# Front of a two-block network kernel in one block, gate weights repeated by bf16 products, and the first attention by two pairs of heads

## The edit

`constants`, `norm_stage`, `top2_steps` and `ffn0_stage` are replaced by one block, `front_stage`, whose loops are unrolled. x is loaded in four pieces, each with a semaphore of its own; the weights of the expert layer are asked for behind them. The gate takes the two best logits without a softmax: their weights are 1 / (1 + e) and e / (1 + e), with e the exponential of the gap. A gate weight is held as a sum of three bf16 parts (`pw`); a bf16 product with the identity turns the parts (`turn_weights`), and a bf16 product with a selector of zeros and ones (`esel`) adds them up and repeats them for 64 hidden features (`repeat_weights`). The bias b2 is held in three bf16 parts likewise. The turned x goes straight from PSUM to `xnT_all`.

In `attn0_stage` two pairs of heads (a couple) are taken together. The scores and the squares of a pair share a PSUM buffer (`ps_AM`), two pairs have buffers of their own, and the values and outputs of a couple are evicted in one instruction each.

```diff
+def front_stage(nc, a, x_all, xnT_all, ident, mask, iota_e, ltri, ones_bf, group_base, one, router, attn_load, attn_loaded, load_tables):
+    XL = 4
+    TPL = NT // XL
+    SMALL = 4 + KPARTS * KPARTS
...
+            def _(sp):
+                for q in range(XL):
+                    sp.dma_start(x_all[:, q * TPL:(q + 1) * TPL, :], x_dram[:, q * TPL:(q + 1) * TPL, :]).then_inc(x_in[q], 16)
...
+            def _(v):
+                for q in range(XL):
+                    v.wait_ge(x_in[q], 16)
+                    for t in range(q * TPL, (q + 1) * TPL):
+                        nc.vector.bn_stats(stats[:, t:t + 1, :], x_all[:, t:t + 1, :]).then_inc(norm_step, 1)
...
+                for g in range(NG):
+                    if g > 1:
+                        v.wait_ge(xT_done, g - 1)
+                    for j in range(TPG):
+                        t = g * TPG + j
+                        ins = nc.vector.tensor_scalar(xn[g % 2][:, j, :], x_all[:, t, :], mean[:, t:t + 1], rstd[:, t:t + 1],
+                                                      ALU.subtract, ALU.mult)
+                    ins.then_inc(xn_ready, 1)
...
+                v.wait_ge(lg_done, NG)
+                v.wait_ge(cs, 4)
+                gstep(1, nc.vector.tensor_tensor(wt[:, :, :], ps_l, bc(rb[:, :], 1, NT), ALU.add))
...
+                for k in range(KPARTS):
+                    ins = nc.vector.tensor_copy(pw[:, :, 0:KPARTS, k * E:(k + 1) * E], bc(src[:, :, :], 2, KPARTS))
...
+                for g in range(NG):
+                    for c in range(FC0):
+                        v.wait_ge(h_ready, g * FC0 + c + 1)
+                        v.wait_ge(w_done, g * FC0 + c + 1)
+                        nc.vector.tensor_tensor(hw[:, c, :], h[:, c, :], ps_w[c % 2][:, :], ALU.mult).then_inc(hw_ready, 1)
+                    v.wait_ge(y_done, g + 1)
+                    xs = x_all[:, g * TPG:(g + 1) * TPG, :]
+                    nc.vector.tensor_tensor(xs, xs, ps_y[:, :, :], ALU.add).then_inc(y_added, 1)
...
+            def _(pe):
...
+                def hidden(g, cs):
+                    for c in cs:
+                        if g > 0:
+                            pe.wait_ge(h_ready, (g - 1) * FC0 + c + 1)
+                        nc.tensor.matmul(ps_h[c][:, :], w1[:, c, :], xnT_all[:, g * GT:(g + 1) * GT], start=True, stop=True).then_inc(h_done, 1)
+                def turn_weights(g):
+                    if g > 0:
+                        pe.wait_ge(wT_kept, g)
+                    for j in range(TPG):
+                        parts = pw[:, g * TPG + j, :, :].rearrange("p j c -> p (j c)")
+                        ins = nc.tensor.matmul(ps_g[:, j * P:(j + 1) * P], parts, ident_bf[:, :], start=True, stop=True)
+                    ins.then_inc(wT_done, 1)
+                def repeat_weights(g, cs):
+                    for c in cs:
+                        if c >= 2 or g > 0:
+                            pe.wait_ge(hw_ready, g * FC0 + c - 1)
+                        nc.tensor.matmul(ps_w[c % 2][:, :], esel[:, c, :, :].rearrange("p e f -> p (e f)"), wT[g % 2][:, :],
+                                         start=True, stop=True).then_inc(w_done, 1)
+                def outputs(g):
+                    pe.wait_ge(hw_ready, (g + 1) * FC0)
+                    if g > 0:
+                        pe.wait_ge(y_added, g)
+                    for j in range(TPG):
+                        rows = slice(j * P, (j + 1) * P)
+                        for c in range(FC0):
+                            nc.tensor.matmul(ps_y[:, j, :], hw[:, c, rows], w2[:, c, :], start=(c == 0), stop=False)
+                        ins = nc.tensor.matmul(ps_y[:, j, :], wT[g % 2][:, rows], b2s[:, :], start=False, stop=True)
+                    ins.then_inc(y_done, 1)
+                pe.wait_ge(cs, 3)
+                for g in range(NG):
+                    turn_x(g)
+                    if g == 1:
+                        pe.wait_ge(small, 16 * SMALL)
+                    if g > 0:
+                        route(g - 1)
+                route(NG - 1)
+                pe.wait_ge(weights, 16 * 2)
+                hidden(0, range(FC0))
+                pe.wait_ge(cs, 9)
+                pe.wait_ge(pw_ready, 1)
+                turn_weights(0)
+                pe.wait_ge(b2_step, 2 * KPARTS)
+                for g in range(NG):
+                    pe.wait_ge(wT_kept, g + 1)
+                    repeat_weights(g, (0, 1))
+                    if g < NG - 1:
+                        hidden(g + 1, (0, 1))
+                    repeat_weights(g, (2, 3))
+                    if g < NG - 1:
+                        hidden(g + 1, (2, 3))
+                        turn_weights(g + 1)
+                    outputs(g)
...
 def attn0_stage(...):
...
                 def scores(b, p):
-                    pe.wait_ge(qk_ready, b * PAIRS + p + 1)
+                    i, n = p % 2, b * PAIRS + p
+                    pe.wait_ge(qk_ready, n + 1)
+                    if later(b, p):
+                        pe.wait_ge(M_ready, n * 2 - 2)
...
                 def batch(b, bb, behind, g, gating):
-                    for p in range(PAIRS):
+                    for u in range(COUPLES):
+                        p = 2 * u
                         scores(b, p)
-                        if behind or p > 1:
-                            outputs(b * PAIRS + p - 2, p % 2)
-                        if p < PAIRS - 1:
-                            project_qk(b, p + 1)
+                        scores(b, p + 1)
+                        if behind or u > 0:
+                            outputs(b * COUPLES + u - 1)
+                        if u < COUPLES - 1:
+                            project_qk(b, p + 2)
...
+                        squares(b, p)
+                        squares(b, p + 1)
...
+                        values(b, u, bb)
+                        if behind and u == 0:
+                            project_out(b - 1)
+                        if u < COUPLES - 1:
+                            project_qk(b, p + 3)
...
-                        values(b, p, bb)
-                        squares(b, p)
...
                 def batch(b, bb, behind, g, gating):
-                    for p in range(PAIRS):
-                        mask_A(b * PAIRS + p)
+                    for u in range(COUPLES):
+                        for i in range(2):
+                            mask_A(b * PAIRS + 2 * u + i, i)
...
-                        mask_M(b * PAIRS + p, p % 2)
+                        for i in range(2):
+                            mask_M(b * PAIRS + 2 * u + i, i)
```

More of the change, by code:

```diff
@@ L73, in rolled @@
         body(i)
[L76 to L111, removed]
@@ L114, in norm_stage @@
[L114 to L211, removed]
-                            ins = nc.tensor.matmul(ps_l[i][:, j, :], xT[i][:, j * P:(j + 1) * P], router[:, :],
-                                                   start=True, stop=True)
-                        ins.then_inc(lg_done, 1)
-                rolled(pe, NG // 2, group)
-            @block.gpsimd
-            def _(pool):
-                def group(half):
-                    g = half * 2
-                    for i in range(2):
-                        if xn_all is not None:
-                            pool.wait_ge(xn_ready, g + i + 1)
-                            nc.gpsimd.tensor_copy(xn_all[:, bass.ds((g + i) * TPG, TPG), :], xn[i][:, :, :]).then_inc(xn_kept, 1)
-                    for i in range(2):
-                        pool.wait_ge(xT_ready, g + i + 1)
-                        nc.gpsimd.tensor_copy(xnT_all[:, bass.ds((g + i) * GT, GT)], xT[i][:, :]).then_inc(xT_kept, 1)
-                rolled(pool, NG // 2, group)
-                pool.wait_ge(xT_kept, NG)
-                if xn_all is not None:
-                    pool.wait_ge(xn_kept, NG)
@@ L428, in attn0_stage @@
     NSTEPS, GSTEPS = 9, 13
+    COUPLES = PAIRS // 2
     slots, skew, rv_dram = a["slots"], a["skew"], a["rv_table"]
@@ L431, in attn0_stage @@
         xb = [m.sb(f"a0xb{i}", [P, T]) for i in range(2)]
-        qk = m.sb("a0qk", [P, 2, T])
-        vv = [m.sb(f"a0v{i}", [P, 2, P]) for i in range(2)]
-        AT = [m.sb(f"a0AT{i}", [P, HB]) for i in range(2)]
+        qk = [m.sb(f"a0qk{i}", [P, 2, T]) for i in range(2)]
+        vv = m.sb("a0v", [P, 2, 2, P])
+        AT = [[m.sb(f"a0AT{i}{h}", [P, HB]) for h in range(2)] for i in range(2)]
         MT = [[m.sb(f"a0MT{i}{h}", [P, HB]) for h in range(2)] for i in range(2)]
@@ L470, in attn0_stage @@
         ps_qk = m.ps("a0ps_qk", (P, 2, T))
-        ps_v = m.ps("a0ps_v", (P, 2, P))
-        ps_A = [m.ps(f"a0ps_A{i}") for i in range(2)]
-        ps_M = [m.ps(f"a0ps_M{i}") for i in range(2)]
-        ps_o = m.ps("a0ps_o")
+        ps_v = m.ps("a0ps_v", (P, 2, 2, P))
+        ps_AM = [[m.ps(f"a0ps_AM{i}{h}") for h in range(2)] for i in range(2)]
+        ps_o = m.ps("a0ps_o", (P, 2, T))
         ps_g = m.ps("a0ps_g", (P, 512))
@@ L588, in project_qk, with later @@
```

(178 more changed lines are left out.)

375 lines of the change are left out of this document (209 added, 166 removed).

## What the kernel has to compute

```python
x = L0_attn_x                                   # (16, 256, 128)
xn = _layernorm(x, axis=-1)
x = x + _L0_attn_ref(xn, W_q, W_k, W_v, W_o) + _L0_ffn_ref(xn, router_w, router_b, W1, b1, W2, b2)

# _L0_attn_ref: 16 heads of 64, a second-order linear attention, step by step over t
k_C = einsum('bhk,bhkv->bhv', k_t, C_QV);  G = G + k_t[..., :, None] * k_C[..., None, :]
S_K = S_K + k_t[..., :, None] * k_t[..., None, :]
C_QV = C_QV + q_t[..., :, None] * v_t[..., None, :]
o_t = einsum('bhk,bhkv->bhv', q_t, einsum('bhkj,bhjv->bhkv', S_K, C_QV) - G)

# _L0_ffn_ref: 8 experts of 64 hidden features, the two best weighted
routing_weights = softmax(x @ router_w + router_b)
top_k_weights, top_k_indices = top_k(routing_weights, 2)
top_k_weights = top_k_weights / sum(top_k_weights)
routing_mask = zeros.at[b_idx, t_idx, top_k_indices].set(top_k_weights)
h1 = gelu(einsum('btd,nde->btne', x, W1) + b1)
output = sum((einsum('btne,nef->btnf', h1, W2) + b2) * routing_mask[..., None], axis=-2)
```

## Where the time went without the edit

| what | value |
|---|---|
| median of 3 runs | 1775.18 us (1761.94 to 1776.92) |
| profiled execution, its own time | 1773.67 us |
| span of the profile | 1772.1 us |
| PE busy (TensorE matmul) | 1612.4 us, 91% |
| DVE busy (VectorE) | 917.8 us, 52% |
| ACT busy (ScalarE) | 752.9 us, 42% |
| PE busy from 0 to 44 us, granted clock | 16.12 us, 1.00 |
| PE busy from 62 to 90 us, granted clock | 16.50 us, 0.88 |
| PE busy from 134 to 180 us, granted clock | 41.82 us, 0.89 |
| PE busy from 400 to 600 us, granted clock | 200.00 us, 1.00 |

### Profiler output for the unedited kernel

One profiled execution on the slowest core, in us unless ns is written; L12 is line 12 of the kernel. 1 busy time (PEld: TensorE's weight loads), 2 busy tenths in 40 slices (PEclk: granted clock), 3 DMA queues, 4 the chain that ended last, 5 costly groups with the idle time before them and its releaser, 6 DMA issues. The chain is left out here.

```text
span 1772.1 us, 39751 instructions
## 1 busy us (share of the span) xinstructions
PE 1612.4 (91%) x14552; PEld 1267.3 (72%) x14552; DVE 917.8 (52%) x3198; ACT 752.9 (42%) x2111; POOL 297.4 (17%) x377
## 2 busy tenths in 40 slices
PE   3599999999999999999959999977999999999995
PEld 3366788888888888888835656645777777777774
DVE  3322554545454545454532222225777777777774
ACT  1232122222222222222222222228887888887873
POOL 1000220010111111110052000001232233233222
PEclk9999899999999999999979999998999999999998
DMA  1200750000000000000024233218888888888886
GB/s 48 63 0 0 73 102 19 4 10 6 7 4 7 6 5 6 5 6 7 7 89 132 73 106 107 77 62 237 254 229 244 247 232 251 247 238 224 242 239 178
DMA packets 230781, 181.43 MB, mean 102 GB/s; under 512 B 82591, under 2 KB 219641, under 8 KB 230640
## 3 DMA queue, kind: packets, MB, share of 16 engines
q1 hardware_dynamic: 225266, 167.14, 35.0%
q0 software_dynamic: 5376, 12.44, 2.4%
HBM read 103.60 MB, written 75.78 MB: 101 GB/s over the span
## 5 line engine op out<-in xcount | busy, mean ns | idle before, releaser
L769 DVE TENSOR_TENSOR a0MT<-a0ps_M,mask 128x384 f32<-128x384 f32 x256 | 142.5, 557 | 223.2 <-PE a0ps_M L614 223.2
L1542 ACT ACTIVATE a1Pm<-a1Pm,a1nmx 128x256 f32<-128x256 f32 x512 | 255.7, 505 | 0.8 <-DVE a1nmx L1604 0.8
L1604 DVE CUSTOM_DVE_ANT_0 a1Pm<-a1ps_S,a1Sb 128x256 f32<-128x256 f32 x512 | 196.2, 420 | 88.6 <-issue 84.8
L722 ACT ACTIVATE a0oT<-a0ps_o 128x256 f32<-128x256 f32 x128 | 49.1, 383 | 441.3 <-PE a0ps_o L626 326.1
L1537 ACT ACTIVATE a1Rt<-a1ps_R 128x384 f32<-128x384 f32 x264 | 128.7, 487 | 113.1 <-PE a1ps_R L1402 93.5
L1421 PE MATMUL a1ps_T<-ident,a1Pm 128*128 128x128 f32 x1024 | 156.6, 275 | 0.0
L1157 DVE TENSOR_TENSOR f1hid<-f1ge,f1ps_b 128x512 f32<-128x512 f32 x80 | 54.9, 687 | 193.7 <-PE f1ps_b L1090 186.2
L612 PE MATMUL a0ps_M<-a0AT 128*128 128x256 f32 x512 | 153.7, 382 | 1.2 <-DVE a0AT L764 1.2
L764 DVE TENSOR_TENSOR a0AT<-a0ps_A,mask 128x384 f32<-128x384 f32 x256 | 130.8, 552 | 39.4 <-PE a0ps_A L595 39.4
L586 PE MATMUL a0ps_qk<-xnT_all,a0w_in 128*128 (+1 forms) x512 | 146.6, 409 | 1.4 <-PEq L310 1.4
L1402 PE MATMUL a1ps_R<-rel_st,a1stk 72*128 72x192 bf16 x528 | 90.0, 253 | 45.2 <-ACT a1Rt L1537 24.1
(11 more groups left out here) (242 smaller groups left out, 3009.1 us busy)
## 6 DMA issues: line engine op xcount, KB each, us to landing
skew<-a1Rt SPq DMA_DIRECT2D x132, 384.0 KB, 5.3
a1Sb<-skew SPq DMA_DIRECT2D x131, 384.0 KB, 5.4
a1stk<-parts SPq DMA_DIRECT2D x153, 64.0 KB
a1stk<-parts SPq DMA_DIRECT2D x51, 192.0 KB
parts<-a1prt SPq DMA_DIRECT2D x18, 384.0 KB, 5.6
f1w<-in_L_ffn_w_kernel SPq DMA_DIRECT2D x16, 344.0 KB, 3.0
f1w<-in_L_ffn_w_kernel SPq DMA_DIRECT2D x16, 320.0 KB, 3.3
f1wo<-in_L_ffn_wo_kernel SPq DMA_DIRECT2D x16, 320.0 KB, 4.4
```

The lines of the kernel that those rows point to most:

```text
L769: nc.vector.tensor_tensor(MT[i][h][:, :], ps_M[h][:, 0:HB], mask[:, :], ALU.mult).then_inc(M_ready, 1)
L1542: nc.scalar.activation(Pm[:, place(h), :], Pm[:, place(h), :], ACT.Exp, bias=nmx[it][:, h:h + 1], scale=-1.0, accum_out=den[it][:, h:h + 1 ...
L1604: nc.vector.tensor_tensor_reduce(out=Pm[:, place(h), :], in0=ps_S[hp % 2][:, n, :], in1=bias_of(it, hp, n), scale=-1.0, scalar=3.0e38, op0 ...
```

## On the chip

The kernel now needs 5.1% less time.

The kernel after takes 1681.17 us (median of 4 runs, 1679.14 to 1682.57). The kernel before, run beside it, takes 1773.51 us (4 runs, 1761.94 to 1776.92). The ratio is 0.9488, with a 95% interval of 0.9449 to 0.9527: 92.3 us less by the medians.

The account below looks back on a forecast made before the run. It took the front as a chain of waits with no engine as limit and the first attention as TensorE-bound; 57 us plus 13 us made 70 us less, forecast 1705 us, range 1685 to 1727.

Parts of the forecast that it names:

- the first attention: TensorE-bound stage: two pairs at a time halve the changes between narrow and full weights, about 0.1 us a pair, 13 us.
- the front: Stretch before the first attention, a chain of waits between stages with no engine as limit: loses about 57 us.
- the earlier and shorter statistics: Start of the front: x comes in four pieces, bringing the norm's statistics some 6 us forward.
- the norm without turns between engines: Front's norm: no longer turning between engines with a drained queue, it saves perhaps 7 us.
- the wait for weights: Before the gate: the 5.86 us wait for weights asked for after the norm goes.
- the gate chain: Front's gate: stays at about 12 us, as the softmax goes and three bf16 copies come.
- the eight groups: Front's expert groups: 9.2 to 10.1 us each, lower end taken, against 14.0; 8 x 4.8 = 38 us saved.
- the similar gap before the scores: First attention: gap taken as similar to the 0.17 us before query and key weights; together about 0.1 us a pair saved.
- The rival that was feared: First attention: query-product eviction and shared buffers lose 1.3 us in each of 64 couples, 83 us, 1788 us; chance 0.01.

Follow-up runs that it names:

- with 7: Kernel after with the values' product between the two pairs' scores and the query and key product between the parted outputs; 1718.61 us, ratio 0.9688.

## Looking back

### Why the prediction missed

The prediction had the direction and the order of the two causes right. It gave the change 70 us, and 92.3 were measured. Of the 22.3 us between them, 11.3 lie in the first attention, whose saving was about half of what was measured, 4.5 in the front, and some 6.5 in code that the change does not touch. The measured time left the range by 3.8 us, so the first attention is the largest error, but not the only one that would have decided it.

**The front, forecast 57 us, measured 61.5 us.** Each step, with its forecast: the earlier and shorter statistics brought the first normalised tile 7.9 us forward, from 22.2 to 14.3 (6 forecast); the norm without turns between engines 8.0 (7); the wait for weights 5.9 (6); the gate chain 1.7 (0); the eight groups 111.9 - 73.9 = 38.0 (38). The first normalised tile of the kernel before is this row of its timeline:

```profile
22.21 2.13 DVE L172 TENSOR_SCALAR n0xn<-x_all,n0mean,n0rstd 128x128 f32<-128x128 f32 x8
```

The groups are the largest single piece of the whole gain. They were priced by what stays on TensorE, and the mean group came to 73.9 / 8 = 9.2 us, as forecast; that it came so near is partly luck. The six groups in the middle took 8.53 us each, below the 9.2 to 10.1 forecast, because the prediction priced them by the lengths of rows in the profile (3.69 us of hidden products, 1.16 us of outputs in a slice), which overlap the next row: by distances between starts they take 3.4 and 1.01 us. The first group took 12.2 us and the last 10.5, with a granted clock of 0.74 from 46 to 58 us and 0.79 from 112 to 120.1, and brought the mean up to the forecast. Before the change a group in the middle took 13.09 us. Of the 4.6 us that it lost, 2.6 come from the gate products (3.66 us with a wait of 1.09 for VectorE, 1.1 us after) and 2.0 from four slices of outputs (1.50 us each, 1.01 after). That split is read from the starts of the products; the gate products were not put back alone. With the new front alone the kernel took 1705.09 us against 1767.60, 62.5 us less, and the first attention was as long as before.

**The first attention, forecast 13 us, measured 24.3 us: the step that failed.** The prediction read 0.17 us of gaps before the loads of the query weights, added "the similar gap before the scores", and put the saving of taking two pairs together at "about 0.1 us a pair". The mechanism was right, fewer changes of the weights' shape, and the term mis-sized: 24.3 us in 128 pairs are 0.19 us a pair. A pair had three changes of the weights' shape: squares to scores, scores to outputs, outputs to query product. Two pairs together have three where they had six, so a pair loses one and a half. By the runs that put changes back, each costs 0.08 to 0.13 us, which makes 0.13 to 0.20 us a pair and 16 to 25 us in all; the measured gain lies at the upper end. The prediction's own gaps, 0.17 us at two places and half of them saved, come to 0.17 us a pair and 22 us; it cut them to 0.1 without a row that asked for it. The third change, from scores to outputs, it did not count. The cost of a change is clearest in the distance between starts, not in idle time: 128-column products of the squares start 0.22 us apart, and the scores start 0.32 us behind the last; values, of the same shape as the squares, start 0.22 us behind them. Runs that put changes back into the couples show the cause. With 5 changes, the values' product between the scores, the stage grew by 14.5 us, and with 7 by 33.9 us, past the kernel before, though evictions and buffers stayed by couples. That the larger evictions and buffers made TensorE wait less is refuted: it was idle for 9.8 us of the stage before the change and 14.4 after.

The Trainium skill says on the page "TensorEngine Tiling (Array Packing)", under "Tiling Modes", that switching the tiling mode, and not merely the tile, drains TensorE. The traces agree in so far as each change put back cost time, 0.08 to 0.13 us with the 64-row and 64-column weights of the attention and 0.12 us with the 8-row weights of the bias product; that a drain takes it, no run here shows.

**The unchanged rest, forecast 0, measured 8.8 us in the profiled executions.** 7.3 us of it lie in the second attention, from its first to its last eviction of relative scores. That stretch in the traces of the kernel before and of the kernel after (first and last start):

```profile
L1537 ACT ACTIVATE a1Rt<-a1ps_R x264: 467/490/524, 1190.2 to 1745.8; 128x384 f32<-128x384 f32 x132
```

```profile
L1542 ACT ACTIVATE a1Rt<-a1ps_R x264: 468/490/529, 1102.8 to 1651.1; 128x384 f32<-128x384 f32 x132
```

It lasted 555.6 us before and 548.3 after. With the kernel after changed only in the front's bias product it lasted 554.8 us, with the new front alone 550.9, with the couples alone 548.5. The same code thus takes between 548 and 556 us in these executions, 554.8 with couples and 550.9 without them among the rest, and its difference is no effect of the change that these runs could show. The kernel before alone spread from 1761.94 to 1776.92 us in its four runs. By the medians, 92.3 us less 61.5 and 24.3 leave 6.5 us. What sets the length of this stage in an execution was not tested.

**The rival that was feared**, a stall of 1.3 us a couple on the eviction of the query product and on the PSUM buffers that scores and squares now share, did not come: a couple takes 9.47 us, 0.37 less than two pairs.

The main cause of the 92.3 us is the new front, 61.5 us, of which 38.0 are the eight expert groups: a group takes 9.2 us on the mean, where it took 14.0, because its gate products and its slices of outputs take TensorE less time and the wait for VectorE between them is gone. The other 23.5 us of the front are an earlier start of the norm, a norm in one run, no wait for weights, and a shorter gate chain. The second cause is the halved number of changes of the weights' shape in the first attention, 24.3 us.

### What to carry to other kernels

Where TensorE is busy without a break, count the changes of the weights' shape in one round and price each by the distance between starts, not by the idle column: here 0.08 to 0.13 us each made 24 us of 717 in the attention, and 0.24 us of a slice of 1.25 in the expert layer. Put products of one narrow shape next to each other, and give a small product full rows where zeros can fill them. A stage bound by a chain between engines can be priced by what is left on its busiest engine, but by distances between starts and with its first and last round apart: lengths gave 9.2 us a group, the groups in the middle took 8.5, and the first and the last 12.2 and 10.5.

### What was not expected of the hardware

An 8-row product of 128 columns among 128-row products costs more than a product of the same columns on all 128 rows: a slice takes 1.25 against 1.01 us. And the second attention, with its code untouched, differed by 7.3 us between the two profiled executions, more than half of the 13 us that the prediction gave the couples.
